# Attention softmax denominators: probabilities added on GpSimd, one product with ones per chunk, three shared banks

**Profiler page.** The page is one execution under the profiler, slowest core; times in us unless marked ns, Lnnn a source line. Parts: engine busy times, 40 slices in busy tenths (PEclk is TensorE's granted clock), DMA queues, the critical chain, the costliest instruction groups (busy, mean ns, idle before and its releaser), DMA issues. The chain is left out here.

```text
span 1046.0 us, 13900 instructions
## 1 busy us (share of the span) xinstructions
PE 845.7 (81%) x4837; PEld 470.4 (45%) x4837; DVE 658.1 (63%) x1044; ACT 411.3 (39%) x597; POOL 250.4 (24%) x287
## 2 busy tenths in 40 slices
PE   2545447689999999999899999998857897788764
PEld 0222226456465464564554655644324444444331
DVE  4999981451753726717427447174126999999994
ACT  1343331004435234243253342443525655555552
POOL 4968744001020020020100200200012333333311
PEclk9999999659999998999899999998968999999996
DMA  6334443306013060050050310750031111110000
GB/s 183 92 98 150 142 162 86 66 2 151 11 46 88 11 157 18 3 131 11 24 140 11 93 49 4 217 197 12 11 126 46 51 51 41 61 41 12 20 21 30
DMA packets 43828, 74.84 MB, mean 72 GB/s; under 512 B 9453, under 2 KB 20871, under 8 KB 43639
## 3 DMA queue, kind: packets, MB, share of 16 engines
q1 hardware_dynamic: 38375, 59.85, 19.4%
q0 software_dynamic: 5392, 14.16, 5.3%
HBM read 31.63 MB, written 16.92 MB: 46 GB/s over the span
## 5 line engine op out<-in xcount | busy, mean ns | idle before, releaser
L992 DVE TENSOR_REDUCE attn_part_max<-attn_work 128x1 f32<-128x512 f32 (+3 forms) x384 | 199.8, 551 | 138.7 <-PE attn_work L866 106.5
L955 ACT ACTIVATE attn_probs<-attn_scoresT 128x1024 f32<-128x1024 f32 (+1 forms) x192 | 152.1, 811 | 200.3 <-PE attn_scoresT L915 136.5
L863 PE MATMUL attn_work<-attn_k_stack,attn_q_stack 96*128 96x512 f32 (+3 forms) x384 | 152.2, 444 | 14.4 <-DVE attn_part_max L992 5.5
L838 PE MATMUL attn_work<-xT,attn_w 128*128 128x512 f32 x576 | 147.6, 410 | 5.2 <-issue 3.3
L1375 PE MATMUL feed_gu<-xT,feed_xT 128*128 128x352 bf16 x512 | 94.4, 345 | 43.9 <-DVE feed_gu_sb L1272 43.9
L817 POOL TENSOR_TENSOR attn_attnT<-attn_out_copy,attn_rdenom 128x512 f32<-128x512 f32 x16 | 20.5, 1278 | 456.4 <-DVE attn_rdenom L1024 456.4
L912 PE MATMUL attn_scoresT<-attn_q_stack,attn_k_stack 98*128 98x512 f32 (+3 forms) x384 | 124.7, 401 | 3.1 <-DMA attn_q_stack<-attn_max_rows 2.8
L838 PEld LDWEIGHTS attn_work<-xT,attn_w 128*128 128x128 f32 x576 | 110.6, 197 | 35.8 <-issue 10.2
L863 PEld LDWEIGHTS attn_work<-attn_k_stack,attn_q_stack 96*128 96x128 f32 x384 | 76.6, 206 | 105.6 <-DVE attn_part_max L992 90.7
L1375 PEld LDWEIGHTS feed_gu<-xT,feed_xT 128*128 128x128 bf16 x512 | 52.3, 106 | 82.8 <-DVE feed_gu_sb L1272 51.6
L886 PE MATMUL attn_outT<-attn_probs,attn_v 128*32 128x512 f32 (+3 forms) x768 | 83.5, 507 | 2.6 <-ACT attn_out_copy L966 2.6
(11 more groups left out here) (114 smaller groups left out, 1122.7 us busy)
## 6 DMA issues: line engine op xcount, KB each, us to landing
attn_q_stack<-attn_qk SPq DMA_DIRECT2D x96, 128.0 KB, 3.6
attn_k_stack<-attn_qk POOLq DMA_DIRECT2D x64, 128.0 KB, 4.6
h_scratch<-prep_hid SPq DMA_DIRECT2D x16, 256.0 KB, 2.0
attn_k_stack<-attn_qk SPq DMA_DIRECT2D x32, 128.0 KB, 4.4
attnT_scratch<-attn_attnT SPq DMA_DIRECT2D x16, 256.0 KB, 2.4
feed_attn_in<-attnT_scratch SPq DMA_DIRECT2D x16, 256.0 KB, 3.0
feed_h_in<-h_scratch SPq DMA_DIRECT2D x16, 256.0 KB, 2.7
out_dram<-feed_y SPq DMA_DIRECT2D x16, 256.0 KB, 2.0
```

The costliest lines, as they stand in the source:

```text
L838: mm = pe.matmul(bank[:, :], w[:, y, wp, kc, :], xT[:, xp, kc, b * S + c * C:b * S + (c + 1) * C], start=(m == 0 and kc == 0), stop=(m == ...
L863: mm = pe.matmul(bank[:, 0:nk], q_stack[b][0:3 * HD, h, t * P:(t + 1) * P], k_stack[b][0:3 * HD, h, k0:k0 + nk], start=True, stop=not diag ...
L955: act.activation(probs[:, s % 2, hp * 2:hp * 2 + 2, 0:nq], scoresT[hp][:, :, 0:nq], ACT.Exp, scale=SM_SCALE).then_inc(probs_made, 1)
L992: dve.tensor_reduce(part_max[:, k0 // C, h, t:t + 1], work[u][:, 0:nk], AX_X, ALU.max, negate=True).then_inc(work_free[u], 1)
```

**Timings so far.**

| what | us |
|---|---|
| median of three runs (lowest, highest) | 1046.83 (1046.08, 1048.26) |
| the profiled execution: its own time / its span | 1047.85 / 1046.0 |
| TensorE busy in the span | 845.7 |
| VectorE / ScalarE / GpSimd busy | 658.1 / 411.3 / 250.4 |
| VectorE reductions of the score pieces, x384, mean ns | 199.8 busy, 551 |
| the first pair's reductions, with nothing attended beside them, start of the first / of the combining step after the last | 193.0 / 228.3 |
| ScalarE exponentials, x192, mean ns | 152.1 busy, 811 |
| products with ones, x768, busy | 81.8 |
| products with the values, x768, busy | 83.5 |
| VectorE reciprocals of the denominators, x64, mean ns | 56.9 busy, 925 |

**Task.**

```python
h = weight[x] + 2.0 * einsum('bsr,rd->bsd', lora_A[x], lora_B)     # x: (2, 1024) tokens, 512 wide
# attention on layernorm(h): 16 heads of 32
att = einsum('bhqd,bhkd->bhqk', q, k) / sqrt(32)
att = where(causal, att, -inf)
att = softmax(att, axis=-1)
out = einsum('bhqk,bhkd->bhqd', att, v).transpose(0, 2, 1, 3).reshape(B, T, C)
h = h + out @ W_out.T
h = h + ffn(layernorm(h))      # gate, up and down products on an fp8 grid, 1408 wide
```

**Change tried.** GpSimd adds the exponentials of each later step of a chunk onto those of its first step, and TensorE multiplies the sum by ones once per chunk, in one of the shared banks. The bank of the denominators becomes a third shared bank, the probabilities get a third buffer, and `vT` lies in the space of the keys' high part. The denominators are copied by ScalarE straight into `rdenom` and inverted there. The copies and the normalising have other slots, the last chunk's after the next pair has begun. The hardware loop over the middle groups is written out. The diff, cut:

```diff
-    vT = sb("vT", [P, S])
+    vT = qk[:, 1, 0, :].bitcast(F32)
     q_stack = [sb(f"q_stack{u}", [P, GH, S], F32R) for u in range(2)]
     k_stack = [sb(f"k_stack{u}", [P, GH, S], F32R) for u in range(2)]
     v = [sb(f"v{u}", [P, QT, P]) for u in range(2)]
-    probs = sb("probs", [P, 2, GH, C])
+    probs = sb("probs", [P, 3, GH, C])
     part_max = sb("part_max", [P, 2, GH, QT])
     neg_max = sb("neg_max", [P, GH, QT])
     neg_max_parts = sb("neg_max_parts", [P, 2, GH, QT])
     max_rows = sb("max_rows", [2 * GH * QT, P])
     out_copy = sb("out_copy", [P, C])
-    denom_copy = sb("denom_copy", [P, C])
     rdenom = sb("rdenom", [P, C])
     attnT = sb("attnT", [P, 2, C])
     go = sb("go", [P, 1])
@@ -590,14 +589,14 @@
 
     scoresT = [ps(f"scoresT{u}", [P, 2, C]) for u in range(2)]
     outT = ps("outT", [P, C])
-    denom = ps("denom", [P, C])
-    work = [ps(f"work{u}", [P, C]) for u in range(2)]
+    NB = 3
+    work = [ps(f"work{u}", [P, C]) for u in range(NB)]
...
+    PROBS_SLOT = [0, 1, 2, 1, 2, 1, 0, 1, 0, 1, 0, 1]
+    LAST_STEP = [max(s for s in range(NS) if STEPS[s][0] == c) for c in range(NC)]
+    FIRST_STEP = [min(s for s in range(NS) if STEPS[s][0] == c) for c in range(NC)]
+    ADDS = [sum(STEPS[r][1] > 0 for r in range(s + 1)) for s in range(NS)]
+    NA = ADDS[-1]
+    OUT_AT = (LAST_STEP[0] + 2, 0)
+    ONES_AT = (LAST_STEP[0] + 2, 3)
+    DENOM_AT = (LAST_STEP[0] + 2, 3)
+    ATTN_AT = (LAST_STEP[0] + 6, 0)
+
+    def slot_user(s):
+
+        before = [r for r in range(s) if PROBS_SLOT[r] == PROBS_SLOT[s]]
+        if before:
+            return before[-1], 0
+        return [r for r in range(NS) if PROBS_SLOT[r] == PROBS_SLOT[s]][-1], 1
+
+    def sums_at(s):
+
+        c, j, q0, nq = STEPS[s]
+        return probs[:, PROBS_SLOT[FIRST_STEP[c]], :, q0 - c * C:q0 - c * C + nq]
...
+    for piece in WEIGHTS:
+        count(-1, piece)
+    for before, now, ahead, weights in halves():
+        if ahead is not None:
+            for piece in FIRST:
+                count(ahead[0], piece)
+        if before is not None:
+            count(before[0], ("d", NC - 1))
+        for slot in range(NS * SLOTS):
+            if now is not None and (slot // SLOTS, slot % SLOTS) == ONES_AT:
+                count(now[0], ("d", 0))
+            if ahead is not None:
+                for piece in AT[weights][slot]:
+                    count(ahead[0], piece)
+    count(2 * G - 1, ("d", NC - 1))
...
-        half(None, (0, 0, 0))
-        half((0, 0, 0), (1, 1, 0), weights=True)
-        half((1, 1, 0), (2, 0, 1))
-        with eng.Fori(1, G - 1) as g:
-            half((g * 2, 0, g), (g * 2 + 1, 1, g), weights=True)
-            half((g * 2 + 1, 1, g), (g * 2 + 2, 0, g + 1))
-        half((2 * G - 2, 0, G - 1), (2 * G - 1, 1, G - 1))
-        half((2 * G - 1, 1, G - 1), None)
...
+        def normalise(i, c):
+            pool.wait_ge(rdenom_made, i * NC * RQ + (c + 1) * RQ)
+            pool.wait_ge(out_copied, i * NC + c + 1)
+            if later(i, 1):
+                pool.wait_ge(attn_stored[c], i * 16)
+            pool.tensor_tensor(attnT[:, c, :], out_copy[:, :], rdenom[:, :], ALU.mult
+                               ).then_inc(attn_made, 1)
+
         def attend_slot(i, b, g, s, slot):
-            c = ends_chunk(s, slot)
-            if c is not None:
-                pool.wait_ge(rdenom_made, i * NC * RQ + (c + 1) * RQ)
-                pool.wait_ge(out_copied, (i * NC + c) * 2 + 2)
-                if later(i, 1):
-                    pool.wait_ge(attn_stored[c], i * 16)
-                pool.tensor_tensor(attnT[:, c, :], out_copy[:, :], rdenom[:, :], ALU.mult
-                                   ).then_inc(attn_made, 1)
-
-        turns(pool, prepare, attend_slot)
+            if (s, slot) == ATTN_AT:
+                normalise(i, 0)
+            if s < NS and slot == 2 and STEPS[s][1] > 0:
+                c, j, q0, nq = STEPS[s]
+                if j == 1:
+                    pool.wait_ge(values_made, i * NS + FIRST_STEP[c] + 1)
+                else:
+                    pool.wait_ge(probs_added, i * NA + ADDS[s] - 1)
+                pool.wait_ge(probs_made, i * 2 * NS + 2 * s + 2)
+                pool.tensor_tensor(sums_at(s), sums_at(s), probs[:, PROBS_SLOT[s], :, 0:nq], ALU.add
+                                   ).then_inc(probs_added, 1)
+
+        def finish(i, b, g):
+            normalise(i, NC - 1)
+
+        turns(pool, prepare, attend_slot, finish, 8)
...
+        def denominators(i, c):
+
+            n = NUMBER[i, ("d", c)]
+            pe.wait_ge(work_free[n % NB], n // NB)
+            pe.wait_ge(probs_added, i * NA + ADDS[LAST_STEP[c]])
+            for h in range(GH):
+                mm = pe.matmul(work[n % NB][h * HD:(h + 1) * HD, :], onesf[:, 0:HD],
+                               probs[:, PROBS_SLOT[FIRST_STEP[c]], h, :], start=True, stop=True)
+            mm.then_inc(work_made, 1)
+
+        def finish(i, b, g):
+            denominators(i, NC - 1)
 
         def attend_slot(i, b, g, s, slot):
             if s == NS:
-                values(i, b, NS - 1, False)
-                values(i, b, NS - 1, True)
+                values(i, b, NS - 1)
                 return
+            if (s, slot) == ONES_AT:
+                denominators(i, 0)
             c, j, q0, nq = STEPS[s]
             if slot >= 2:
-                if s >= 1:
-                    values(i, b, s - 1, slot == 3)
+                if s >= 1 and slot == 2:
+                    values(i, b, s - 1)
...
+                if c == 0:
+                    for k in (1, 2):
+                        act.wait_ge(stack_in[b][k], stacked(i, b, k))
...
-                if later(i, 1) or s >= 2:
-                    act.wait_ge(probs_used, i * NS + max(s - 1, 0))
-                act.activation(probs[:, s % 2, hp * 2:hp * 2 + 2, 0:nq], scoresT[hp][:, :, 0:nq],
+                user, ago = slot_user(s)
+                if ago == 0 or later(i, 1):
+                    if STEPS[user][1] == 0:
+                        act.wait_ge(work_made, NUMBER[i - ago, ("d", STEPS[user][0])] + 1)
+                    else:
+                        act.wait_ge(values_made, (i - ago) * NS + user + 1)
+                        act.wait_ge(probs_added, (i - ago) * NA + ADDS[user])
+                act.activation(probs[:, PROBS_SLOT[s], hp * 2:hp * 2 + 2, 0:nq], scoresT[hp][:, :, 0:nq],
                                ACT.Exp, scale=SM_SCALE).then_inc(probs_made, 1)
-            c = ends_chunk(s, slot)
-            if c is not None:
-                end = NS if s == NS else s - 1
-                act.wait_ge(probs_used, i * NS + end)
-                if later(i, 1) or c > 0:
-                    act.wait_ge(rdenom_made, (i * NC + c) * RQ)
-                act.activation(denom_copy[:, :], denom[:, :], ACT.Copy).then_inc(out_copied, 1)
-                if later(i, 1) or c > 0:
-                    act.wait_ge(attn_made, i * NC + c)
-                act.activation(out_copy[:, :], outT[:, :], ACT.Copy).then_inc(out_copied, 1)
-
-        turns(act, prepare, attend_slot)
+            if (s, slot) == OUT_AT:
+                copy_out(i, 0)
+            if (s, slot) == DENOM_AT:
+                copy_denom(i, 0)
+            if s == NS:
+                copy_out(i, NC - 1)
+
+        def copy_out(i, c):
+            act.wait_ge(values_made, i * NS + LAST_STEP[c] + 1)
+            if later(i, 1) or c > 0:
+                act.wait_ge(attn_made, i * NC + c)
+            act.activation(out_copy[:, :], outT[:, :], ACT.Copy).then_inc(out_copied, 1)
+
+        def copy_denom(i, c):
+            n = NUMBER[i, ("d", c)]
+            act.wait_ge(work_made, n + 1)
+            if later(i, 1) or c > 0:
+                act.wait_ge(attn_made, i * NC + c)
+            act.activation(rdenom[:, :], work[n % NB][:, :], ACT.Copy).then_inc(work_free[n % NB], 1)
+
+        def finish(i, b, g):
+            copy_denom(i, NC - 1)
+
+        turns(act, prepare, attend_slot, finish, 0)
...
+        def reciprocals(i, c, k):
+
+            if k == 0:
+                freed(dve, NUMBER[i, ("d", c)])
+            cols = slice(k * C // RQ, (k + 1) * C // RQ)
+            dve.reciprocal(rdenom[:, cols], rdenom[:, cols]).then_inc(rdenom_made, 1)
+
         def attend_slot(i, b, g, s, slot):
-            def reciprocals(c, k):
-
-                if k == 0:
-                    dve.wait_ge(out_copied, (i * NC + c) * 2 + 1)
-                    if later(i, 1) or c > 0:
-                        dve.wait_ge(attn_made, i * NC + c)
-                cols = slice(k * C // RQ, (k + 1) * C // RQ)
-                dve.reciprocal(rdenom[:, cols], denom_copy[:, cols]).then_inc(rdenom_made, 1)
-
-            if s == NS:
-                for k in range(RQ):
-                    reciprocals(NC - 1, k)
-            elif slot in (1, 3):
-
-                for c in range(NC - 1):
-                    after = next(m for m in range(NS) if ends_chunk(m, 0) == c)
```

(149 more changed lines are left out.)

5 lines of the change are left out of this document (2 added, 3 removed).

**Estimate beforehand.** TensorE was taken to set the time where the change acts, busy for 56.85 of 59 us in a middle pair. Products, bank, middle sums and last-pair sums: 1047 - 44 - 4 + 7 + 9 = 1015 us, range 1000 to 1034.

**After the run.** Run time went down by 4.1%.

| what | before | after |
|---|---|---|
| median of four runs each, us (lowest, highest) | 1046.45 (1043.06, 1048.26) | 1003.12 (1002.83, 1003.93) |
| ratio with its 95% interval | | 0.9591 (0.9566 to 0.9616) |
| profiled execution, its time / span | 1047.85 / 1046.0 | 1003.20 / 1001.4 |
| TensorE / VectorE / GpSimd busy | 845.7 / 658.1 / 250.4 | 785.0 / 651.1 / 508.7 |

The kernel became 4.1% faster. The useful marks in both traces are the eight starts of the step that combines a pair's maxima: they come once a pair, at its end, and cut the span into the same four stretches.

The account below looks back on a forecast made before the run.

Parts of the forecast that it names:

- TensorE bound in the middle pairs, 44 us for the products: Seven middle pairs: TensorE sets the time, so products with ones removed from it save 6.3 us each, 44 us.
- The third bank, 4 us: First pair: its reductions run alone for 35 us while 48 need 26; the third bank gains 4 us.
- The sums: 7 us in the middle pairs, 9 in the last: GpSimd's sums nearly fit beside score pieces, losing 1 us a pair, 7 us; in the last pair nothing hides them, 9 us.
- The way to the other side: GpSimd slowed beside busy VectorE: full sum 7.1 us, middle pairs gain nothing, last loses 20 us, about 1062 us; slower 0.06.

**Why the prediction was right in its direction and size, and wrong in its account.**

A pair is the attention of four heads of one batch; beside seven of the eight pairs the next is prepared, and the shared banks are used in turn, as a ring.

**Main cause.** The kernel fell from 1046.5 to 1003.1 us mainly because two things were done together: TensorE makes two products with ones a pair in place of the equal of nine, and a third shared bank lets it run ahead of VectorE, which empties the banks. With the products taken out of the kernel before alone, it took 1025.1 us. With the change whole but for the third bank, it took 1064.9 us; there the denominators, too, go through the ring of two, where they had a bank of their own before. With the change whole, but the products made again as a load, it took 1047.2 us. That last kernel makes the equal of eleven products a pair and still pays for GpSimd's sums. With 16 us for the sums and about 10 for the two products too many taken off, it would stand near 1021 us. By this estimate about 25 us come without any product removed: 10 from the bank before the first pair is attended, about 8 from the loop written out, and the rest in the seven pairs. In a middle pair at the full clock the kernel before took 67 us, without most products 64.6 us, and with the third bank as well 61.0 us. The loop written out in the kernel before, and nothing else, gave 8.3 us, 1039.1 against 1047.4.

**TensorE bound in the middle pairs, 44 us for the products.** The prediction read TensorE as busy for 56.85 of 59 us and took each removed product off the time at its own length. This step failed as it was put. With two banks, TensorE also waited for VectorE, under and between its products: the weight loads of the score pieces stood for 92.3 us. Without the products these waits came into the open, 26.9 us of TensorE's own idle time in place of 5.5. A full-clock pair gained 2.4 us and not 6.3, and the seven pairs 15.1 us and not 44. Only with the third bank were the products worth nearly what was said: put back, the nine of a pair cost 7.1 us at the full clock, so the seven removed are worth 5.5 us a pair (7.1 x 7 / 9), 39 us in seven pairs, or 34 us by the whole stretch of seven (43.2 x 7 / 9). The price was also too high, 0.98 us for 512 queries from one stretch of the last pair, where 0.79 was measured. And the stretch of 59 us was not a whole pair, which takes 67 us from one pair's maxima to the next.

The Trainium skill, in "Perfetto Trace Analysis", section "Identifying the Most-Contended Engine", says that the busy share of matmuls is a poor measure of how near TensorE is to its limit, because matmuls are pipelined. The trace agrees that the share misleads: 98% before (65.80 of 67.0 us) hid the 92.3 us for which weight loads waited.

**The third bank, 4 us.** The prediction gave it the first pair alone. There it gave more: the stretch up to the first pair's maxima went from 228.3 us before to 218.0 after, and it took 228.1 us in the changed kernel with two banks. The first pair's reductions took 26.5 us in place of 35.3, right at the 26 us that 48 of them need, where the prediction took less than half of that room. In the middle pairs it gave nothing by the prediction. What it is worth there depends on the rest. With the products still made it comes to about 9 us, an estimate: 478.8 us in the kernel before with its loop written out, plus 5.0 for the sums and 9.6 for two products more, against 484.8 in the changed kernel with the products put back. With the products gone it is 35 us: 471.9 us in the kernel before with few products, 436.6 in the changed kernel without sums. The other slots and the third probability buffer, which also tell these two apart, brought nothing in the changed kernel with two banks and no sums (487.2 us). And it is 54.7 us, 496.3 against 441.6, where the denominators have to share the ring as well. In this last comparison about 31 us are the granted clock, which was 0.88 to 0.97 with two banks and 0.97 to 1.00 with three after the first of these pairs (pair by pair, time multiplied by clock adds up to 458 and 434 us).

**The sums: 7 us in the middle pairs, 9 in the last.** The mechanism was right, and the sizes were near. Taken out, the sums gave back 5.0 us in the seven middle pairs together and 11.0 in the last, and the kernel took 982.9 us. The last pair grew by 12.1 us over before: 11.0 for the sums, and 1.1 that is left of two parts which the prediction did not have. Products removed from the kernel before alone shortened it by 4.5 us (52.1 to 47.6), and some other part of the change took back 5.6 (53.2 without sums); which, was not tried.

**The loop.** The prediction had no term for the loop that was written out. The two pairs that open its two turns took 8.7 us less without it. Of these, 6.2 lie in the pair at the jump back, where the trace of before has a gap of 3.3 us and then 24 products at a lowered clock, 8.42 us in place of 5.73. The other 2.5 lie in a stretch at a granted clock of 0.66, with TensorE busy; that they come from the loop is not shown. The same loop left no gap in the trace of the kernel before with few products. What makes the gap stays open.

**The way to the other side.** GpSimd slowed beside VectorE, 7.1 us for a full sum and 1062 us in all, did not come about: a full sum took 4.56 us with VectorE busy for 34.56 of a pair's 61 us beside it, and sums of 512 took 1.27 us as the multiplications of that size had before. Why the last block's additions take 1.77 us was not tried.

**The total.** 1015 us was forecast and 1003.1 measured. The missing 12 us are the loop (8) and the bank in the first pair (6 more), less 3 by which the last pair grew beyond its term, and 1 us in the rest. The middle pairs' products, bank and sums together came to 37 us (45.4 less the loop's 8.7), just what the prediction had, 44 less 7. That is luck in part: its products were too dear and its bank was worth nothing there, and the two errors about cancel. With two banks the changed kernel took 1064.9 us, 50 us above the same forecast.

**What to carry to other kernels.**

When work is taken from TensorE while it reads as busy, look first at what its weight loads wait for. If that is a bank that another engine empties, part of the work only filled the wait: here its removal gave 2.4 us of about 5.5 in a pair, until the ring had one bank more. A removal that frees a bank and gives it to the ring can be worth far more than the removal alone. Sums moved to an idle GpSimd are nearly free while other work paces the pair (5.0 us in seven pairs), and cost 11.0 us in the last, which has no other work beside it.

**What the runs showed of the hardware.**

- Short waits and a low clock stood together. With two banks TensorE waited 24.1 us in 75 waits of at most 0.6 us for the reductions, and the granted clock of the seven pairs was 0.92; with three it waited 8.3 us in 28 and had 0.98. In the low stretches the same product took 0.76 us in place of 0.48, and a pair of equal work took 72.2 us at 0.88 and 66.7 us at 0.97. The waits alone do not set it: the kernel before with few products waited 26.9 us in 84 and had 0.96.
- The hardware loop, whose body is two pairs, left a gap of 3.3 us at its jump back, and the 24 products behind it took 8.42 us in place of 5.73. In the trace of the kernel before with few products the same loop left no gap.
- GpSimd adding 2048 fp32 numbers a partition takes 4.56 us, and beside it the reductions of VectorE took 547 ns, where they had taken 551.
